# Last attention of a two-layer gated stack: values with tokens on partitions and the softmax sums from columns of ones, with new orders of work on all engines

**Profile.** How to read it: one execution, slowest core, us unless ns; L and a number is a source line. 1 busy time by engine, 2 the same in 40 slices (tenths; PEclk the granted TensorE clock), 3 DMA queues, 4 the chain that set the end, 5 groups by cost and what they waited for, 6 DMA issues and landing times.

```text
span 120.0 us, 3001 instructions; the slowest of 8 cores (117.4 to 120.0 us)
## 1 busy us (share of the span) xinstructions
PE 107.2 (89%) x1127; PEld 83.8 (70%) x1127; DVE 86.5 (72%) x266; ACT 60.7 (51%) x153; POOL 33.6 (28%) x52
## 2 busy tenths in 40 slices
PE   6759999995999999996998999999999999999930
PEld 4447977784766886474665775759999988989830
DVE  0335598668789996889999988589974647275882
ACT  1525076529859277412925951835873634605500
POOL 1130268648360062315503237300000200001211
PEclk9975555999999999999999999999999999999999
DMA  1699795000000000000000000000000000000101
GB/s 50 157 297 334 192 307 210 25 0 0 5 0 5 5 0 0 0 0 0 5 0 0 0 11 0 0 5 0 0 0 0 5 0 0 0 5 3 31 16 44
DMA packets 3551, 5.14 MB, mean 43 GB/s; under 512 B 1224, under 2 KB 2896, under 8 KB 3280
## 3 DMA queue, kind: packets, MB, share of 16 engines
...
## 4 chain that ended last, share of the span: by engine, by line
PE 40%; issue 28%; POOL 15%; DVE 11%; ACT 3%; POOLq 1%; DVEq 0%
PE ps L908 36%; POOL rstd L250 4%; PE ps L915 2%; POOL wraw L234 2%; ACT PT L341 2%; PE ps L1197 1%; DVE src L593 1%; POOL bkf L309 1%; DVE wraw L647 1%; DVE wraw L649 1%; DVE wax L636 1%; POOL mv L242 1%; POOL keep L299 1%; DVE xn L593 1%; POOL hT L314 1%
## 5 line engine op out<-in xcount | busy, mean ns | idle before, releaser
L908 PE MATMUL ps<-zeros 128*128 128x256 bf16 x112 | 19.4, 317 | 1.1 <-POOL zeros L219 1.1
L341 ACT ACTIVATE PT<-ps,small 128x256 f32<-128x256 f32 x32 | 13.3, 467 | 11.1 <-PE ps L908 11.1
L908 PE MATMUL ps<-w_s,PT 128*128 128x128 f32 x128 | 16.5, 277 | 0.0
L908 PE MATMUL ps<-xmT,w_s 128*128 128x256 f32 x64 | 16.4, 384 | 0.0
L908 PEld LDWEIGHTS ps<-w_s,PT 128*128 128x128 f32 x128 | 15.8, 192 | 0.7 <-issue 0.2
L250 POOL TENSOR_TENSOR rstd<-mv,mhalf 128x2 f32<-128x2 f32 x10 | 7.4, 739 | 30.8 <-DVE mv L585 30.3
L908 PEld LDWEIGHTS ps<-zeros 128*128 128x128 bf16 x112 | 12.4, 115 | 4.5 <-POOL zeros L219 1.1
L908 PEld LDWEIGHTS ps<-xmT,w_s 128*128 128x128 f32 x64 | 11.1, 190 | 1.4 <-issue 0.4
L858 DVE SCALAR_TENSOR_TENSOR acc<-ps,wgt,acc 128x128 f32<-128x128 f32 x28 | 8.7, 343 | 2.8 <-PE ps L908 2.6
L257 POOL TENSOR_TENSOR rstd<-mv,mhalf 128x1 f32<-128x1 f32 x4 | 2.3, 572 | 21.2 <-DVE mv L878 21.2
L341 ACT ACTIVATE A<-ps 128x1024 f32<-128x1024 f32 x4 | 4.1, 1024 | 4.4 <-PE ps L908 4.4
...
## 6 DMA issues: line engine op xcount, KB each, us to landing
...
```

Of the source, the lines that this page charges most:

```text
L341: act.activation(dst, source, f, **kw).then_inc(done["ScalarE"][g], 1)
L908: return pe.matmul(o, l, r, start=start, stop=stop)
```

**Starting point.**

| what | value |
|---|---|
| median of 3 runs | 122.27 us (121.75 to 122.68) |
| profiled execution: its time, its span | 121.8 us, 120.0 us |
| spans of the 8 cores | 117.4 to 120.0 us |
| busy share of the span: TensorE, VectorE, ScalarE, GpSimd | 89%, 72%, 51%, 28% |
| VectorE busy, 28 to 42, 42 to 55, 55 to 65, 65 to 76 us | 12.46, 10.96, 9.79, 9.42 us |
| TensorE busy, 90 to 101, 101 to 113, 113 to 120 us | 11.00, 11.96, 2.11 us |
| a sum over keys (L787, s_u), one of 4 | 1212 ns |
| load of the quantized weights wraw: issue to landing | 8.2 us |
| issue of wdir, the load after wraw | 3.60 us |

**Reference program.**

```python
def _attention(src, Wq, bq, Wk, bk, Wv, bv, Wo, bo):      # the last attention, 16 heads of 8
    q = (src @ Wq + bq).reshape(B, T, NHEAD, HEAD_DIM)
    k = (src @ Wk + bk).reshape(B, T, NHEAD, HEAD_DIM)
    v = (src @ Wv + bv).reshape(B, T, NHEAD, HEAD_DIM)
    scores = jnp.einsum('bqhd,bkhd->bhqk', q, k) * scale
    probs = jax.nn.softmax(scores, axis=-1)
    out = jnp.einsum('bhqk,bkhd->bqhd', probs, v).reshape(B, T, d)
    return out @ Wo + bo
...
# layer 0: cross attention with squared scores (stages a_), a feed-forward part with x, h and the
#          weights quantized to fp4 in blocks of 16 (w_, f_)
# layer 1: masked cross attention (c_), then the last part: layer norm, _attention (s_), layer norm,
#          8 experts with the top 2 weighted (g_, e_), layer norm
```

**Modification.**

- Last attention: the values go to a zero-filled buffer vs, two heads side by side with a column of ones each (nine columns a head), tokens on partitions. The product takes the transposed exponentials as weights (64 columns) and 18 moving columns; the outcome has tokens on partitions and the sums in columns of their own. VectorE takes their inverse and multiplies (s_r, s_n), TensorE transposes and ScalarE copies (s_oT). The stages s_u, s_rx, s_rT and s_o of VectorE go.
- GpSimd's two products over the weights' 1120 columns are done in two halves each.
- Normalization x1 and x4 uses scalar_tensor_tensor in place of tensor_scalar.
- The load `small` is part of `consts`; `rows` is loaded in two parts, the first right after the quantized weights.
- New ORDER on all engines and new IDLE.

```diff
-        sm4 = sb("sm4", [G, T, HEADS]); rcx = sb("rcx", [G, T, P]); rc4 = sb("rc4", [G, N])
+        rc4 = sb("rc4", [G, T, HEADS]); vs = sb("vs", [G, TB, PAIRS, 2 * (HD + 1)]); o4 = xn0
...
                 sp.dma_start(xin[:, 0], x_v[:, 0:T, :]).then_inc(ld_x[0], 16)
-                sp.dma_start(small[:], small_in).then_inc(ld_small, 16)
                 sp.dma_start(const[:], consts).then_inc(ld_const, 16)
                 sp.dma_start(w0T[:, WV0:WO0 + 1], w0b).then_inc(ld_w0b, 16)
                 sp.dma_start(par[:], par_in).then_inc(ld_par, 16)
                 sp.dma_start(wraw[:], ffn).then_inc(ld_ffn, 16)
+                sp.dma_start(rows[:, 0:2 * P], wide(rows_in[0:2 * P])).then_inc(ld_bo, 16)
                 sp.dma_start(wdir[:], wdir_in).then_inc(ld_dir, 16)
                 sp.dma_start(msk[:].rearrange("p g t s -> p (g t) s"), m_v).then_inc(ld_m, 16)
-                sp.dma_start(rows[:], wide(rows_in)).then_inc(ld_rows, 16)
+                sp.dma_start(rows[:, 2 * P:R_END], wide(rows_in[2 * P:R_END])).then_inc(ld_rows, 16)
                 sp.dma_start(gw_s[:], gw).then_inc(ld_gate, 16)
...
-                    last = pl.memset((vz[:, 0], ones[:], vz[:, 1])[k], (0.0, 1.0, 0.0)[k])
+                    last = pl.memset((vz[:, 0], ones[:], vz[:, 1], vs[:])[k], (0.0, 1.0, 0.0, 0.0)[k])
...
                     by_block = wraw[:].rearrange("p (b k) -> p b k", k=BLK)
-                    pl.tensor_tensor(by_block, by_block, rep((wrc, wsc)[k][:], 2, BLK), ALU.mult)\
+                    scale, half = (wrc, wsc)[k], WB // 2
+                    pl.tensor_tensor(by_block[:, :half], by_block[:, :half], rep(scale[:, :half], 2, BLK), ALU.mult)
+                    pl.tensor_tensor(by_block[:, half:], by_block[:, half:], rep(scale[:, half:], 2, BLK), ALU.mult)\
                         .then_inc(done["GpSimd"][g], 1)
...
+                def counted(g, k):
+
+                    after(act, "GpSimd", "cleared", WEIGHTS, 3)
+                    half = slice(64 * k, 64 * k + 64)
+                    at = (HD + 1) * k + HD
+                    copy(g, vs[half, :, :, :, at:at + 1].rearrange("p g b r x -> p (g b) r x"),
+                         ones[half, 0:G * TB * PAIRS].rearrange("p (b r x) -> p b r x", r=PAIRS, x=1))
...
                 def s_v(g, h):
                     after(act, "TensorE", "s_v", g)
                     half = slice(64 * h, 64 * h + 64)
-                    copy(g, spread(vz[:, g], h), ps[g][half, 2 * BANK:2 * BANK + N]
-                         .rearrange("p (b c q d) -> p b c q d", b=TB, q=2, d=HD))
+                    after(act, "GpSimd", "cleared", WEIGHTS, 3)
+                    copy(g, vs[half, g, :, :, (HD + 1) * h:(HD + 1) * h + HD], ps[g][half, 2 * BANK:2 * BANK + N]
+                         .rearrange("p (b r d) -> p b r d", b=TB, d=HD))
...
-                def s_rx(g, k):
-                    after(act, "VectorE", "s_r", g)
-                    on_columns(g, rcx, sm4)
-
-                def s_rT(g, k):
-                    after(act, "TensorE", "s_rT", g)
-                    copy(g, rc4[:, g], bank(g, 1))
+                def s_oT(g, t):
+                    after(act, "TensorE", "s_oT", g, t)
+                    copy(g, oT4[:, g, P * t:P * t + P], bank(g, t, N, P))
...
                         for t in (k,) if by_tile else range(T):
-                            last = ve.tensor_scalar(dst[:, g, t, :], source(g, t), mv[:, i - 1, g, t, 0:1],
-                                                    rstd[:, i - 1, g, t:t + 1], ALU.subtract, ALU.mult)
+                            last = ve.scalar_tensor_tensor(out=dst[:, g, t, :], in0=source(g, t),
+                                                           scalar=mv[:, i - 1, g, t, 0:1],
+                                                           in1=rstd[:, i - 1, g, t:t + 1].to_broadcast([P, P]),
+                                                           op0=ALU.subtract, op1=ALU.mult)
...
-                def s_u(g, t):
-
-                    after(ve, "ScalarE", "s_e", g, t)
-                    end(g, ve.tensor_reduce(sm4[:, g, t].rearrange("p (y x j) -> p x y j", x=2, y=2),
-                                            P4[:, g, t].rearrange("p (x y j s) -> p x y j s", x=2, y=2, s=S),
-                                            AX.X, ALU.add))
-
-                def s_r(g, k):
-                    after(ve, "VectorE", "s_u", g, T - 1)
-                    end(g, ve.reciprocal(sm4[:, g], sm4[:, g]))
-
-                def s_o(g, k):
-                    after(ve, "TensorE", "s_av", g, T - 1)
-                    after(ve, "ScalarE", "s_rT", g)
-                    end(g, ve.tensor_tensor(oT4[:, g], bank(g, 0), rc4[:, g], ALU.mult))
+                def s_r(g, t):
+
+                    after(ve, "TensorE", "s_av", g, t)
+                    end(g, ve.reciprocal(rc4[:, g, t].rearrange("p (r h) -> p r h", h=2),
+                                         bank(g, t, 0, PAIRS * 2 * (HD + 1))
+                                         .rearrange("p (r x) -> p r x", r=PAIRS)[:, :, HD:2 * HD + 2:HD + 1]))
+
+                def s_n(g, t):
+                    after(ve, "VectorE", "s_r", g, t)
+                    end(g, ve.tensor_tensor(o4[:, g, t].rearrange("p (h d) -> p h d", d=HD),
+                                            bank(g, t, 0, PAIRS * 2 * (HD + 1))
+                                            .rearrange("p (h x) -> p h x", h=HEADS)[:, :, 0:HD],
+                                            rep(rc4[:, g, t], 2, HD), ALU.mult))
...
                     if t == 0:
 
                         after(pe, "ScalarE", "s_v", g, 1)
-                    for b in range(2):
-                        at = P * t + S * b
-                        for q in range(2):
-                            for c in range(Q4):
-                                pr = 2 * c + q
-                                last = mm(ps[g][32 * c:32 * c + 32, at:at + S], vz[:, g, Q4 * (2 * t + b) + c, q, :],
-                                          PT4[:, g, t, P * pr + S * b:P * pr + S * b + S], q == 0, q == 1)
-                    end(g, last)
-
-                def s_rT(g, k):
-                    after(pe, "ScalarE", "s_rx", g)
-
-                    after(pe, "ScalarE", "s_t", g, 0)
-                    turned(g, bank(g, 1), rcx)
+                        after(pe, "ScalarE", "counted", WEIGHTS, 1)
+                    wide = 2 * (HD + 1)
+                    for pr in range(PAIRS):
+                        for b in range(2):
+                            at = BANK * t + wide * pr
+                            last = mm(ps[g][64 * b:64 * b + 64, at:at + wide], PT4[:, g, t, P * pr + S * b:P * pr + S * b + S],
+                                      vs[:, g, 2 * t + b, pr, :])
+                    end(g, last)
+
+                def s_oT(g, t):
+                    after(pe, "VectorE", "s_n", g, t)
+                    end(g, pe.transpose(bank(g, t, N, P), o4[:, g, t], ident))
 
                 def s_b(g, k):
 
@@ -1224,7 +1231,7 @@
                     end(g, mm(bank(g, 2), ident, flat(srcb[:, g]), True, False))
 
                 def s_o(g, k):
-                    after(pe, "VectorE", "s_o", g)
+                    after(pe, "ScalarE", "s_oT", g, 1)
...
     "TensorE": """
-        a_k.0:0 a_xT.0:0 a_q.0:0 a_ssk.0:0 a_v.0:0 a_k.0:1 a_ssq.0:0 a_s.0:0 a_s.1:0 a_sh.0:0 a_sh.1:0
-        a_v.0:1 a_xT.0:1 a_av.0:0 a_rqT.0:0 c_k.0:0 a_q.0:1 a_av.1:0 c_v.0:0 a_r.0:0 a_o.0:0 a_ssq.0:1
-        w_t.0:2 w_t.1:2 w_t.2:2 f_xT.0:0 c_m.0:0 a_s.1:1 a_ssk.0:1 f_xT.1:0 f_gu.0:0 f_gu.1:0 a_sh.1:1
-        a_s.0:1 a_sh.0:1 c_k.0:1 f_r.1:0 a_rqT.0:1 a_av.0:1 a_av.1:1 a_r.0:1 f_r.0:0 a_o.0:1 f_hT.0:0
-        c_m.0:1 c_v.0:1 f_dn.0:0 f_hT.1:0 f_dn.1:0 f_xT.0:1 c_xT.0:0 f_xT.1:1 c_s.0:0 f_gu.0:1 f_gu.1:1
-        c_pT.0:0 c_av.0:0 f_r.0:1 s_xT.0:0 f_r.1:1 s_k.0:0 s_q.0:0 s_v.0:0 f_hT.0:1 s_s.0:0 s_s.1:0
-        s_sh.0:0 s_sh.1:0 f_dn.0:1 f_hT.1:1 f_dn.1:1 c_xT.0:1 c_s.0:1 s_t.0:0 s_t.1:0 c_pT.0:1 c_av.0:1
-        s_av.0:0 s_av.1:0 s_rT.0:0 s_b.0:0 s_o.0:0 s_xT.0:1 s_v.0:1 s_k.0:1 e_xT.0:0 s_q.0:1 g_b.0:0
-        g_l.0:0 e_h.0:0 e_h.3:0 e_h.1:0 s_s.1:1 s_s.0:1 s_sh.1:1 s_sh.0:1 e_h.2:0 g_t.0:0 e_h.5:0
-        e_h.4:0 e_y.0:0 e_y.1:0 e_h.6:0 e_h.7:0 e_h.9:0 e_h.8:0 s_t.1:1 s_t.0:1 e_y.2:0 e_b.0:0 s_av.0:1
-        s_av.1:1 s_rT.0:1 s_b.0:1 e_h.10:0 e_h.11:0 s_o.0:1 e_y.3:0 e_h.12:0 e_h.13:0 e_y.4:0 e_h.14:0
-        e_xT.0:1 e_y.5:0 g_b.0:1 g_l.0:1 e_h.2:1 e_h.3:1 e_h.15:0 e_h.0:1 e_h.1:1 e_h.6:1 e_y.1:1
-        e_h.7:1 g_t.0:1 e_h.5:1 e_y.6:0 e_h.4:1 e_y.0:1 e_y.7:0 e_h.11:1 e_h.8:1 e_b.0:1 e_y.2:1 e_h.9:1
-        e_h.10:1 e_y.3:1 e_y.4:1 e_h.12:1 e_h.13:1 e_h.15:1 e_h.14:1 e_y.5:1 e_y.6:1 e_y.7:1""",
+        a_k.0:0 a_xT.0:0 a_q.0:0 a_k.0:1 a_ssq.0:0 a_v.0:0 a_ssk.0:0 a_s.0:0 a_sh.0:0 a_s.1:0 a_sh.1:0
+        a_av.0:0 a_xT.0:1 a_rqT.0:0 a_av.1:0 c_k.0:0 a_r.0:0 a_q.0:1 a_o.0:0 c_v.0:0 a_ssq.0:1 w_t.0:2
```

(146 more changed lines are left out.)

33 lines of the change are left out of this document (removed).

**After the run.** The kernel now needs 1.6% more time.

The changed kernel takes 124.01 us (median of 5 runs, 123.88 to 124.83), beside 122.04 us for the kernel before on the same chips: the ratio is 1.0165, 95% interval 1.0119 to 1.0212. It is slower than before, where 121.4 us, a little faster, was forecast. The profiled execution of the changed kernel has a span of 123.1 us on its slowest core (core 2).

What follows compares the result with a forecast made beforehand. TensorE, full from 76 us, sets the end; the start and group 0's last attention also count. 122.3 - 2.5 - 0.35 + 0.9 + 1.3 = 121.6 us, put at 121.4 us for better overlap, 8 in 10 between 119.2 and 123.6 us.

Steps and rivals of the forecast that it cites:

- the attention at 2.2 us: Last attention of both groups: added values product time, 0.9 us ahead of the cross attention and 1.3 us in group 1.
- the long middle: VectorE, nearly full from 28 to 65 us, was to carry the start's gain of 2.5 us on.
- Start: Start: weights taken up to 1.8 us earlier, halved GpSimd products give back about 1 us; together 2.5 us off.
- Values product: Last attention on TensorE: 64 weight columns, 18 moving, estimated 2.4 us instead of 1.10 us, 1.3 us more a group.
- Delay of the cross attention behind half the product: Group 0's last attention: half its values product stands ahead of the cross attention's product, delaying it by about 0.9 us.
- Normalization: Before group 1's last attention: the other form of normalization saves about 0.35 us of 0.99 us.
- The way to the other side: Start's gain lost in VectorE's queue before 65 us through later loads or x's chain, 2.2 us product time stays: 123.9 us.

**Why the prediction was wrong.**

The main cause of the measured 2.0 us is the new last attention. With the old one put back and all else changed the kernel took 122.10 us, ratio 1.000 to before; with the new one as the only change it took 125.86 us. The forecast had priced the attention at 2.2 us, close to the 1.9 us between 124.01 and 122.10 us, but by luck of its parts: in the new order the end stretch took less of it, and the zeroing of its buffer, put at nothing, took the rest. Against it the forecast set a larger gain at the start, which did not come. By stretches, forecast and measured: start -2.5 and -0.6 us, the long middle 0 and +1.1 us, ahead of the cross attention +0.9 and +0.8 us, normalization -0.35 and -0.1 us, end +1.3 and +1.4 us. Point by point:

- **Start, forecast 2.5 us earlier: missed, and this is the largest miss.** Parts of the reasoning held: the weights are taken up 1.9 us earlier on the median core; with GpSimd's product in halves the VectorE instruction beside one (0.17 us by itself) is held to 1.00 us, where with the whole product an instruction of 0.42 us had been held to 2.16 us. But only 0.6 us arrived. On 7 of 8 cores TensorE stopped for 1.6 to 2.7 us in the middle of the values product of the first attention (group 0), at the same record, with no engine to wait for. The cause is the next block of instructions, which comes through the same DMA engines as 2 MB of weights that nothing needs before 76 us. With these loads issued only at 22 to 24 us, after group 0's second norm had begun, and not a TensorE instruction changed, the block passed 2.8 to 6.6 us earlier, the gap was gone on all cores, and the kernel took 122.56 us, 1.4 us less. The second norm of group 0 then came 2.7 us earlier than in the kernel before, close to the forecast 2.5 us, though this mark differs by as much between the cores of one execution. The kernel before didn't show the gap, as its order reached those instructions over 3 us behind the block; the same late loads in the kernel before left it at 122.24 us. The Trainium skill, "Runtime: NRT & Kernel Launch", Instruction fetch mechanics, describes refills in blocks of 16 KiB by a DMA queue of the engine's own, "mostly hidden". The packets in this trace (16384 bytes each) agree with the size; "mostly hidden" doesn't hold here, where the queue shares its engines with large loads. Even without the gap the kernel was not faster than before (ratio 1.0043, interval 0.9994 to 1.0092), so this miss alone didn't turn the sign: the zeroing below has a part in it.
- **Values product, forecast 1.3 us more a group: right in kind, a little large in size.** The two halves took 1.11 us each where 64 records had taken 1.10 us. In group 1, from the product's start to the next thing on TensorE, it is 1.97 us (89.23 to 91.20 us) instead of 1.03 us (88.75 to 89.78 us). The end stretch grew by 1.4 us: 0.9 us of product, 0.2 us since two transposes with a wait for VectorE and ScalarE take the place of one pair, and 0.2 us since a larger projection of group 1 moved into the stretch. This split is read from the rows. It is not additive, though: with the old attention in the new order this stretch is still 0.9 us over before, 0.5 us of it between the start of the product and the output projection, so that in the new order the new attention adds only 0.5 us here.
- **Delay of the cross attention behind half the product, forecast 0.9 us: right.** 0.76 us, from the masked scores to the output.
- **Normalization, forecast 0.35 us less by its new form: the instructions did get shorter by that much, but by these rows for another reason, so the number was luck.** The two instructions took 0.61 us instead of 0.99 us before the last attention of group 1. In the old kernel the first of them took 0.74 us and the second, of the same form, 0.34 us; GpSimd's product xb stood beside the first. Kernel before, core 5:

```profile
72.22 0.72 POOL L320 TENSOR_TENSOR xb<-xs,ln2b_s 128x256 f32<-128x256 f32 x1
72.29 0.99 DVE L593 TENSOR_SCALAR src<-xs,mv,rstd 128x128 f32<-128x128 f32 x2
```

The row of VectorE holds both instructions. It is so on all 24 cores of the three kernels with the old order of GpSimd. The new order of GpSimd does this product at the end of the span, and the first instruction takes 0.35 us like the second on all 40 cores of the other five kernels. Undisturbed, the old form takes as long as the new one (0.34 and 0.35 us), so by these rows the saving is that of GpSimd's new order; no run changed the form alone. Only 0.1 us arrived in the stretch (5.08 to 4.99 us), and as little with the old attention put back (4.96 us).
- **Left out of the sum: zeroing the buffer of the values, put at nothing, 0.8 to 1.0 us.** VectorE's instruction for the heads of q stood beside GpSimd's memset. Kernel after, then the kernel with the old attention, both core 0:

```profile
31.17 1.32 DVE L700 TENSOR_SCALAR hT<-qT,const 128x256 f32<-128x256 f32 x1
31.29 1.06 POOL L227 MEMSET vs<- 128x1152 f32 x1
```

```profile
30.46 0.34 DVE L695 TENSOR_SCALAR hT<-qT,const 128x256 f32<-128x256 f32 x1
```

The same VectorE instruction took 0.98 us longer and ended only when the memset was through. It is so on all 16 cores with this memset beside it (with early and with late loads), and it takes 0.34 or 0.35 us on all 24 cores with the old attention put back. The delay was passed on: from the second norm to the feed-forward part of group 0 it is 9.31 us after, 8.48 us before and 8.32 us with the old attention put back (medians of the cores). With the new attention as the only change the memset stood some 12 us later beside other VectorE instructions, and the stretch there grew by 0.8 us too. It is the same kind of hold that the halves were to ease, seen in the profile before (2.16 us for 0.42 us) and not applied to the new memset. The Trainium skill, "GPSIMD Engine Reference", Specifications, says that GpSimd's SBUF interfaces are shared with VectorE, with contention for VectorE's instructions in a 2-port performance mode or with two SBUF inputs. This trace agrees in that the VectorE instruction didn't end before the memset; which mode it runs in no trace here shows.
- **The way to the other side, put at 123.9 us, is close to the time**, and its arithmetic (start's gain lost, product's time kept) is in the main what happened; but it named VectorE's queue, set by later loads or by x's chain, as what eats the gain. It was TensorE's instruction supply, with the memset beside it, so the closeness is in part luck.

What stays open: why the end stretch of the new order is longer with the old attention too is told only in part (0.2 us and 0.5 us of 0.9 us), and the middle holds some 0.3 us of its 1.1 us that no run isolates. No run moves the zeroing alone; its price is read from the rows. How much the clock's falls behind the group 0 product cost the slowest core is not shown by a run either.
